# Projection stage: statistics one block ahead, scatters without ring copies, row store on the sync queue

### What does this kernel compute?

```python
xn = _layernorm(x, axis=-1)
x = x + _L0_gnn_ref(xn, L0_gnn_weight, src, dst, edge_weight) + _L0_mix_ref(xn[None], ...)[0]
x = x + _L0_ffn_ref(_layernorm(x, axis=-1)[None], ...)[0]

def _L0_gnn_ref(xn, weight, row, col, vals):
    h = jnp.einsum('nf,ef->ne', xn, weight)
    return jax.ops.segment_sum(vals[:, None] * h[col], row, num_segments=8192)

def _L0_mix_ref(xn, w_qkv, w_proj, b_proj):
    q, k, v = (xn @ w_qkv)...                 # 8 heads of 64
    q = softmax(q, axis=-1)
    k = softmax(elu(k) + 1.0, axis=-2)        # over the nodes
    out = einsum('bhnd,bhde->bhne', q, einsum('bhnd,bhne->bhde', k, v))
    return out @ w_proj + b_proj
```

### Which lines change?

VectorE's statistics are split from the rest of the preparation and taken one block further ahead; their results get two slots. GpSimd's loop of two ring lots per block becomes one written-out list of 960 scatters that read the tables themselves, with the power operations at fixed places in it. The store of h goes from GpSimd's queue to the sync engine's, and the loads of x are issued one block earlier.

```diff
-        BATCH = (ROWS - EARLY * UNIT) // (2 * BLOCKS)
-        BEFORE = (16 * EARLY * UNIT, 0)
-        ring_i = sb("ring_i", [P, 2, BATCH], I32)
-        ring_r = sb("ring_r", [P, 2, BATCH, 3])
+        PER_BLOCK = (ROWS - EARLY * UNIT) // BLOCKS
+        POWER_AT = PER_BLOCK + 7
...
                 sp.dma_start(xin[:, 0, :, :], x4[0, :, :, :]).then_inc(S["x_ld"][0], 16)
+                sp.dma_start(xin[:, 1, :, :], x4[1, :, :, :]).then_inc(S["x_ld"][1], 16)
...
-                        nxt = (n + 1) % BLOCKS
-                        sp.wait_ge(S["xn_done"], n * BLK)
-                        sp.dma_start(xin[:, 1 - u, :, :], x4[bass.ds(nxt, 1), :, :, :].rearrange("o p a d -> p (o a) d")).then_inc(S["x_ld"][1 - u], 16)
+                        nxt = (n + 2) % BLOCKS
+                        sp.wait_ge(S["xn_done"], (n + 1) * BLK)
+                        sp.dma_start(xin[:, u, :, :], x4[bass.ds(nxt, 1), :, :, :].rearrange("o p a d -> p (o a) d")).then_inc(S["x_ld"][u], 16)
...
+                        sp.wait_ge(S["act_free"], n * 8 + 16)
+                        sp.dma_start(h4[bass.ds(n, 1), :, :, :].rearrange("o p a d -> p (o a) d"), h_sb[:, u, :, :]).then_inc(S["h_st"][u], 16)
...
+                power(0)
                 power(1)
-                for it in turns(pool, BLOCKS // 2):
-                    for u in range(2):
-                        n = it * 2 + u
-                        for h in range(2):
-
-                            wait_apart(pool, S["pool_passed"], S["scat"][h], n * (16 * BATCH) + BEFORE[h])
-                            at = (n * 2 + h) * BATCH + EARLY * UNIT
-                            nc.gpsimd.tensor_copy(ring_i[:, h, :], T.place[:, bass.ds(at, BATCH)])
-                            nc.gpsimd.tensor_copy(ring_r[:, h, :, :], T.rec[:, bass.ds(at, BATCH), :]).then_inc(S["ring"], 1)
-                            wait_apart(pool, S["pool_passed"], S["ring"], n * 2 + h + 1 + EARLY)
-                            for c in range(BATCH):
-
-                                pool.indirect_dma_start(out=A["recs"][:, :],
-                                                        out_offset=bass.IndirectOffsetOnAxis(ap=ring_i[:, h, c:c + 1], axis=0),
-                                                        in_=ring_r[:, h, c, :], in_offset=None).then_inc(S["scat"][h], 16)
-                            if h == 0:
-                                power(n + 2)
-                        pool.wait_ge(S["act_free"], n * 8 + 16)
-                        pool.dma_start(h4[bass.ds(n, 1), :, :, :].rearrange("o p a d -> p (o a) d"), h_sb[:, u, :, :]).then_inc(S["h_st"][u], 16)
...
+                for c in range(EARLY * UNIT, ROWS):
+
+                    pool.indirect_dma_start(out=A["recs"][:, :],
+                                            out_offset=bass.IndirectOffsetOnAxis(ap=T.place[:, c:c + 1], axis=0),
+                                            in_=T.rec[:, c, :], in_offset=None).then_inc(S["scat"][c % 2], 16)
+                    block_no, at = divmod(c - EARLY * UNIT - POWER_AT, PER_BLOCK)
+                    if block_no >= 0 and at == 0:
+                        power(block_no + 2)
...
-                def prep(m, slot, loads, tr0, between):
+                def stats(m, slot, loads):
...
+                def prep(m, slot, tr0, between):
...
-                prep(0, 0, 16, None, lambda: None)
+                stats(0, 0, 16)
+                stats(1, 1, 16)
+                prep(0, 0, None, lambda: None)
...
-                        prep(n + 1, 1 - u, (it + 1 + u) * 16, n * 12 + 8, q_turned)
+                        prep(n + 1, 1 - u, n * 12 + 8, q_turned)
+                        stats(n + 2, u, (it + 2) * 16)
```

More of the change, by code:

```diff
@@ L485, in keys_stage @@
         stat = sb("stat", [P, BLK, 6])
-        mv = sb("mv", [P, BLK, 2])
-        rstd = sb("rstd", [P, BLK])
+        mv = sb("mv", [P, 2, BLK, 2])
+        rstd = sb("rstd", [P, 2, BLK])
         half = sb("half", [P, BLK])
@@ L521, in _ @@
                         sp.wait_ge(S["tr_free"], n * 12 + 8)
                         sp.dma_start(A["qT"][bass.ds(n, 1), :, :].rearrange("o p f -> p (o f)"), qT[:, u, :, :].rearrange("p k t -> p (k t)")).then_inc(S["xt_st"][u], 16)
+                        sp.wait_ge(S["act_free"], n * 8 + 16)
+                        sp.dma_start(h4[bass.ds(n, 1), :, :, :].rearrange("o p a d -> p (o a) d"), h_sb[:, u, :, :]).then_inc(S["h_st"][u], 16)
                 for u in range(2):
                     sp.wait_ge(S["xt_st"][u], 16 * (BLOCKS // 2))
+                    sp.wait_ge(S["h_st"][u], 16 * (BLOCKS // 2))
@@ L526, in _, with power @@
             @block.gpsimd
             def _(pool):
-                def power(count):
-                    pool.wait_ge(S["var"], count)
-                    nc.gpsimd.tensor_tensor(rstd[:, :], mv[:, :, 1], half[:, :], ALU.pow).then_inc(S["rstd"], 1)
+                def power(m):
+                    pool.wait_ge(S["var"], m + 1)
+                    nc.gpsimd.tensor_tensor(rstd[:, m % 2, :], mv[:, m % 2, :, 1], half[:, :], ALU.pow).then_inc(S["rstd"], 1)
                 nc.gpsimd.memset(half[:, :], -0.5).then_inc(S["half"], 1)
@@ L555, in _ @@
-                for u in range(2):
-                    pool.wait_ge(S["h_st"][u], 16 * (BLOCKS // 2))
-                    pool.wait_ge(S["scat"][u], 16 * BATCH * BLOCKS + BEFORE[u])
+                for c in range(EARLY * UNIT, ROWS):
[5 more added lines that the diff above has]
+                        power(block_no + 2)
@@ L559, in _ @@
+                for h in range(2):
+                    pool.wait_ge(S["scat"][h], 16 * (ROWS - EARLY * UNIT) // 2 + (16 * EARLY * UNIT if h == 0 else 0))
             @block.scalar
@@ L587, in _ @@
             def _(dve):
-                def prep(m, slot, loads, tr0, between):
+                def stats(m, slot, loads):
                     dve.wait_ge(S["x_ld"][slot], loads)
-                    norm_tiles(nc, dve, lambda a: xin[:, slot, a, :], stat, mv, m * 2 * BLK, S["bn"], S["dve_passed"])
-                    nc.vector.tensor_scalar(mv[:, :, 1], mv[:, :, 1], EPS, None, ALU.add).then_inc(S["var"], 1)
+                    norm_tiles(nc, dve, lambda a: xin[:, slot, a, :], stat, mv[:, slot, :, :], m * 2 * BLK, S["bn"], S["dve_passed"])
+                    nc.vector.tensor_scalar(mv[:, slot, :, 1], mv[:, slot, :, 1], EPS, None, ALU.add).then_inc(S["var"], 1)
+                def prep(m, slot, tr0, between):
                     dve.wait_ge(S["rstd"], m + 1)
@@ L596, in prep @@
                     for a in range(BLK):
-                        nc.vector.tensor_scalar(xn[:, a, :], xin[:, slot, a, :], mv[:, a, 0:1], rstd[:, a:a + 1],
+                        nc.vector.tensor_scalar(xn[:, a, :], xin[:, slot, a, :], mv[:, slot, a, 0:1], rstd[:, slot, a:a + 1],
                                                 ALU.subtract, ALU.mult).then_inc(S["xn_done"], 1)
```

### Where does the old version spend its time?

The page is one execution under the profiler, slowest core; times in us unless marked ns, Lnnn a source line. Parts: engine busy times, 40 slices in busy tenths (PEclk is TensorE's granted clock), DMA queues, the critical chain, the costliest instruction groups (busy, mean ns, idle before and its releaser), DMA issues. The chain is left out here.

```text
span 4720.3 us, 53006 instructions
## 1 busy us (share of the span) xinstructions
PE 3948.2 (84%) x12283; PEld 1920.8 (41%) x12284; DVE 2336.8 (50%) x5086; ACT 626.4 (13%) x1106; POOL 2713.0 (57%) x2908
## 2 busy tenths in 40 slices
PE   4878878787878558989899999989799994888886
PEld 2124444444444323333333333333355552666665
DVE  7874434343444215555555555555444447655554
ACT  5001111111111000000000000000011111244443
POOL 0667777777777416777777777777100003355654
PEclk7569989898989779999999999999899997999999
DMA  0011111111111157777777777777211112366665
GB/s 17 5 55 46 37 46 37 46 37 46 37 46 37 33 182 208 215 216 216 212 215 214 216 216 212 216 214 216 95 60 62 56 56 116 64 112 113 114 112 94
DMA packets 261991, 536.53 MB, mean 114 GB/s; under 512 B 75143, under 2 KB 112775, under 8 KB 259566
## 3 DMA queue, kind: packets, MB, share of 16 engines
q0 software_dynamic: 166912, 409.24, 33.6%
q1 hardware_dynamic: 94958, 126.12, 7.8%
HBM read 430.06 MB, written 105.11 MB: 113 GB/s over the span
## 5 line engine op out<-in xcount | busy, mean ns | idle before, releaser
L871 POOL DMA_INDIRECT rows<-h_dram,idx x1216 | 1164.3, 958 | 437.0 <-issue 291.9
L955 PE MATMUL sums<-rows,onehot 128*128 128x512 f32 x2432 | 1215.4, 620 | 189.3 <-DMA rows<-h_dram,idx 134.4
L548 POOL DMA_INDIRECT recs_dram<-ring_r,ring_i x960 | 932.9, 972 | 308.9 <-issue 282.9
L955 PEld LDWEIGHTS sums<-rows,onehot 128*128 128x128 f32 x2432 | 406.3, 189 | 987.9 <-DMA rows<-h_dram,idx 447.8
L906 DVE TENSOR_TENSOR y<-y,sums 128x512 f32 x608 | 417.2, 686 | 683.1 <-PE sums L955 672.7
L888 DVE TENSOR_SCALAR onehot<-iota_f,dw 128x128 f32<-128x128 f32 x1226 | 370.0, 356 | 0.0
L1039 POOL TENSOR_TENSOR rstd<-mv,half 128x4 f32<-128x4 f32 x16 | 16.1, 1009 | 524.5 <-DVE mv L1060 524.5
L1468 POOL DMA_INDIRECT out<-w,idx_r x136 | 216.8, 1594 | 153.6 <-DMA out<-w,idx_r 130.0
L1046 ACT ACTIVATE pr<-logit 128x32 f32<-128x32 f32 x16 | 3.7, 229 | 2058.9 <-DVE logit L1090 2058.9
L1172 PE MATMUL up<-tT,w 128*128 128x512 f32 x512 | 253.1, 658 | 0.0
L1184 PE MATMUL down<-mix,hT 128*128 128x512 f32 x512 | 231.5, 596 | 5.9 <-ACT hT L1051 5.9
(11 more groups left out here) (290 smaller groups left out, 5028.4 us busy)
## 6 DMA issues: line engine op xcount, KB each, us to landing
rows<-h_dram,idx POOLq DMA_INDIRECT x1216, 3.7
xin<-in_x SPq DMA_DIRECT2D x17, 1024.0 KB, 7.2
qT_sb<-qT_dram SPq DMA_DIRECT2D x65, 256.0 KB, 4.2
qT_dram<-qT SPq DMA_DIRECT2D x16, 1024.0 KB, 5.2
h_dram<-h_sb POOLq DMA_DIRECT2D x16, 1024.0 KB, 4.8
y<-in_x SPq DMA_DIRECT2D x8, 2048.0 KB, 22.8
yn_dram<-dst_w SPq DMA_DIRECT2D x64, 256.0 KB, 2.1
out<-y SPq DMA_DIRECT2D x16, 1024.0 KB, 4.3
```

What stands on the lines that cost most here:

```text
L548: pool.indirect_dma_start(out=A["recs"][:, :], out_offset=bass.IndirectOffsetOnAxis(ap=ring_i[:, h, c:c + 1], axis=0), in_=ring_r[:, h, c, ...
L871: pool.indirect_dma_start(out=rows[:, slot, :], out_offset=None, in_=A["h"][:, :], in_offset=bass.IndirectOffsetOnAxis(ap=idx[:, u, c:c + ...
L955: ins = nc.tensor.matmul(sums[:, bank(s), :], onehot[:, bank(s), h, :], rows[:, slot, :], start=(h == 0), stop=(h == 1))
```

### How long did it take before?

| | before |
|---|---|
| median of 3 runs | 4725.27 us |
| profiled execution, time / span | 4721.92 us / 4720.3 us |
| granted TensorE clock, mean | 0.919 |
| projection stage | about 304 to 1612 us |
| PE busy, whole span | 3948.2 us (84%) |
| DVE busy | 2336.8 us (50%) |
| POOL (GpSimd) busy | 2713.0 us (57%) |

### Faster or slower?

The edit saved 0.6% of the run time.

| | before | after |
|---|---|---|
| median (6 runs each) | 4721.36 us | 4693.71 us (4691.9 to 4697.66) |
| ratio, 95% interval | | 0.994, 0.9929 to 0.995 |
| span of the profiled execution | 4720.3 us | 4690.8 us |
| first scatter of the projection stage | 315.24 us | 317.77 us |
| last scatter has ended | 1601.74 us | 1573.61 us |

The kernel is 27.7 us faster (medians). In the two traces the next stage begins 31.6 us earlier, and from there to the end the kernel after takes 2.1 us longer (4690.8 - 1580.53 = 3110.3 us against 4720.3 - 1612.14 = 3108.2 us). So the gain lies in the projection stage.

The account below looks back on a forecast made before the run. The prediction took GpSimd's queue length to bound the projection stage: 50 us leave, 3, 3 and 10 us come back, about 35 us net, giving 4690 us, range 4672 to 4708 us.

Parts of the forecast that it names:

- TensorE's wait for the transposed q (175.8 us) is a consequence: Projection stage: TensorE waits 175.8 us because VectorE waits for GpSimd's power operation; removing this wait does not move the end.
- about 50 us leave the queue: GpSimd's projection queue: of 70.7 us for ring copies, their waits, row stores and powers, only powers stay, allowed 20 us.
- GpSimd waits for its own ring copies only: Projection stage: GpSimd's only waits were said to be for its own ring copies, 26.0 us.
- 16 us come back: GpSimd's projection queue: costs of 3, 3 and 10 us set against the 50 us that go.
- the later start: Start of the projection stage: the first scatter waits for the statistics of two blocks, about 3 us.
- some eight holes: Written-out scatters: seven or eight more holes like the early stream's 2.96 us one, up to 20 us, half counted.
- The second term: Projection scatters: written out, 960 at 1.27 us each take 1219 us, 3 us more than before.
- a net gain of 35 us: Projection stage: 50 us leaving, less 3, 3 and 10 us coming back, about 35 us.
- The forecast of 4690 us: Whole kernel: predicted time 4690 us, range 4672 to 4708 us; chance 0.88 of being faster by over 0.2%.
- the holes, if they come, come from the straight-line code: Projection scatters: the early stream's one hole in 128 scatters may come from straight-line code; then seven or eight more come.
- the scatters might cost 0.08 us more each: Projection scatters: fetching new code costs 77 us over 960, kernel about 4757 us; chance of slower 0.06.
- the sync engine has room for the store: Projection stage: the store on the sync engine was said to have room; no size given.

### Why was the prediction right in its mechanism, and where steps were off?

**The main cause.** The change is 27.7 us faster (4693.71 against 4721.36 us) because GpSimd's instruction queue, which sets the end of the projection stage, is 30.7 us shorter (1255.8 against 1286.5 us from the first scatter to the end of the last). The ring copies, the waits on them and the stores of h have left it. With only the store moved to the sync engine the kernel took 4708.52 against 4723.60 us, with only the ring copies taken out 4710.20 against 4730.08 us.

**That TensorE's wait for the transposed q (175.8 us) is a consequence, and taking it away brings nothing**: right. With only the statistics taken earlier, that wait fell to 145.1 us and TensorE was done 34 us earlier, and the kernel was 9 us slower (4732.77 against 4723.60 us). The earlier statistics still count in the whole change: without them, the scatters without ring copies and the moved store brought 18.2 us (4705.36 against 4723.60 us), as the scatters worked 951.3 us and not 933.3 us. That is not TensorE's wait: with a spare power operation on a constant in front of the scatters, and the statistics at their old place, the scatters worked 933.1 us and the ratio was 0.994, that of the whole change.

**That about 50 us leave the queue**: 54.8 us left; what is neither scatter nor gap fell from 70.7 to 15.9 us. That GpSimd waits for its own ring copies only was misread: it also waited 3.95 us for VectorE's statistics of the second block, and the earlier statistics took that wait away.

**That 16 us come back**, as 3 us for the later start, 3 us because written-out scatters go at 1.27 us each, and 10 us for half of some eight holes (long gaps between scatters). The later start was 2.5 us. The second term was too small: without the holes, 960 scatters with their gaps took 1224.0 us, 1.275 us each, which is 8.2 us more than before and not 3; the scatters themselves gave only 0.4 us of it, the gaps that now stand where ring copies stood 7.8 us. That the scatters did not slow down was luck, as nothing in the sum foresaw the second power ahead of them. The holes cost 15.9 us and not 10. On the other side the prediction overlooked that the next stage waited for the last store of h: it began 10.4 us after the last scatter, now 6.9 us. Forecast was a net gain of 35 us; the stage gave 31.6 us and the whole kernel 27.7 us. The forecast of 4690 us came nearer than that, as it was counted from 4725.27 us, and the median of six runs before was 4721.36 us.

**That the holes, if they come, come from the straight-line code**: this step fell, and the number of eight was right by luck. With GpSimd's loop written out and all else as before, the kernel took 4725.24 against 4723.60 us, with one gap of 1.10 us and no hole. With the scatters written out and reading the tables, but the store of h left in GpSimd's queue behind every 60th, there was no hole either. With only the store moved, and the loop and the ring copies kept, there was none, although no other transfer of GpSimd's stands between those scatters. All kernels whose written-out scatters read the tables and had no store of GpSimd's own between them showed eight, 112 scatters apart. So in these runs the holes stand only in written-out scatters without ring copies and without a store among them; what GpSimd does in a hole stays open.

**That the scatters might cost 0.08 us more each, fetching new code, and the kernel take 4757 us**: this did not happen; they took 0.958 us and gaps of 0.30 us as before. No row gave that price, and 77 us on top of the forecast of 4690 us would be 4767 us.

**That the sync engine has room for the store**: right; moving the store alone was worth 15 us, and no cost shows elsewhere: VectorE's wait for the loads of x was 4.9 against 4.7 us, TensorE's wait for the transposed q 161.9 against 175.8 us. The Trainium skill, page "DMA: Bandwidth & Descriptors", section "SWDGE vs HWDGE vs iDMA", has plain transfers go to the sync or scalar engine and keeps GpSimd for the irregular ones. The trace agrees: in the kernel before, the 16 stores held GpSimd 13.1 us (0.817 us each), beside the wait for the last of them at the stage's end.

### What carries over to other kernels?

Look for the engine that hardly waits, and count its queue in instructions; a large wait on another engine may be off the path: here TensorE's fell from 175.8 to 145.1 us, and the stage ended no earlier. When a duration is multiplied by 960, its third digit counts: 1.27 us for 1.275 us was nearly 5 us. When single parts of a change don't add up, compare the durations of the instructions that all the runs have in common before blaming a part.

### What was not expected of the hardware?

**GpSimd's scatters have two tempos.** Most take 0.958 us in some kernels and 0.968 to 0.970 us in others, for the whole stage, and in the run with only the statistics moved the tempo changed behind the 60th scatter, at a power with a store directly behind it. One more power in front of the first scatter set 0.958 us, taking it away set 0.968 us; the single powers further on in the kernel after changed nothing. With the scatters rewritten, the store moved and one power in front, the scatters worked 951.3 us against 933.3 us in the kernel after, since also 72 of them, and not 49, took over 1 us. The 1216 gathers of the later stage differ as well, but not in step: they took 958 ns on average in the kernel after, 951 and 952 ns in the two runs with one power in front and eight holes, and 964 ns in the run with only the ring copies taken out, whose scatters were slow too. What is behind the tempos was not found.

**The scatters beside VectorE's normalisation are slower.** Timeline of the kernel after, around one power:

```profile
1112.88 0.96 POOL L541 DMA_INDIRECT recs_dram<-rec,place_i  x1 [0.30 <-issue]
1113.86 1.04 POOL L533 TENSOR_TENSOR rstd<-mv,half 128x4 f32<-128x4 f32 x1
1114.94 2.12 DVE L591 TENSOR_SCALAR xn<-xin,mv,rstd 128x512 f32<-128x512 f32 x4 [17.99 <-POOL rstd L533]
1115.10 1.28 POOL L541 DMA_INDIRECT recs_dram<-rec,place_i  x1 [0.20 <-issue]
1116.69 1.21 POOL L541 DMA_INDIRECT recs_dram<-rec,place_i  x1 [0.30 <-issue]
...
1118.21 0.96 POOL L541 DMA_INDIRECT recs_dram<-rec,place_i  x1 [0.30 <-issue]
```

The two scatters that begin while VectorE normalises take 1.28 and 1.21 us, the one after them 0.96 us. Over the stage, 30 of the 31 scatters that begin while VectorE normalises take over 1 us, and 19 of the 929 others; in the kernel before it was all 17, and 25 of 943. The Trainium skill, page "DMA: Bandwidth & Descriptors", section "SWDGE vs HWDGE vs iDMA", says that GpSimd writes its descriptors into rings in SBUF and that VectorE can lock it out of SBUF in its 2-port mode; the trace agrees in the coincidence, but no row shows VectorE's mode, and no run here took the normalisation away to show the cause.
